# Spreading the softmax denominators with four bf16 matmuls on three exact parts in place of fp32 ones

## What was changed

The reciprocals are split by VectorE into bf16 parts: a rounded part, the rounded rest, and the rest of that. Each denominator stands on eight rows of `rden`, and a per-row factor (`part_sign`, 0 or -1) leaves one part on rows 0 and 1 of a head, the second on rows 2 and 3, the third on the others. `from_rows` becomes bf16 and has ones for all three. The split is a step of its own on VectorE, in slot 4, behind the last unit too; the spread waits for it. GpSimd builds the new constants at the start.

```diff
-        from_rows = sb("from_rows", [P, TB, P])
+        from_rows = sb("from_rows", [P, TB, P], BF16)
         rden = sb("rden", [P, 2, P])
+        rden_round = sb("rden_round", [P, P], BF16)
+        rden_rest = sb("rden_rest", [P, P])
+        rden_parts = sb("rden_parts", [P, 2, P], BF16)
+        part_sign = sb("part_sign", [P, 2])
...
-            chain(nc.gpsimd.affine_select(out=from_rows[:, :, :], in_=from_rows[:, :, :], compare_op=ALU.not_equal,
-                                          fill=1.0, base=0, pattern=[[-1, TB], [-LD, HG], [0, LD]],
-                                          channel_multiplier=1))
+            for part in range(3):
+                chain(nc.gpsimd.affine_select(out=from_rows[:, :, :], in_=from_rows[:, :, :], compare_op=ALU.not_equal,
+                                              fill=1.0, base=-TB * part, pattern=[[-1, TB], [-LD, HG], [0, LD]],
+                                              channel_multiplier=1))
+            chain(nc.gpsimd.memset(part_sign[:, :], -1.0))
+            for h in range(HG):
+                for i in range(2):
+                    chain(nc.gpsimd.memset(part_sign[h * LD:h * LD + TB * (i + 1), i:i + 1], 0.0))
...
+            def split_rden(u):
+
+                if u == 0:
+                    dve.wait_ge(s["consts"], 5)
+                dve.wait_ge(s["misc_free"], MISC[("den", u)] + 1)
+                chain(nc.vector.tensor_copy(rden_round[:, :], rden[:, u % 2, :]))
+                chain(nc.vector.scalar_tensor_tensor(rden_rest[:, :], rden_round[:, :], part_sign[:, 0:1], rden[:, u % 2, :],
+                                                     ALU.mult, ALU.add))
+                chain(nc.vector.tensor_copy(rden_round[:, :], rden_rest[:, :]))
+                nc.vector.scalar_tensor_tensor(rden_parts[:, u % 2, :], rden_round[:, :], part_sign[:, 1:2], rden_rest[:, :],
+                                               ALU.mult, ALU.add).then_inc(s["rden_parts_ready"], 1)
...
+                    if u >= 1 and t == 4:
+                        split_rden(u - 1)
             misc(("den", NU - 1))
+            split_rden(NU - 1)
...
-                    pe.wait_ge(s["misc_free"], MISC[("den", a)] + 1)
+                    pe.wait_ge(s["rden_parts_ready"], a + 1)
                     for j in range(TB):
-                        last = nc.tensor.matmul(pb[:, j * P:(j + 1) * P], from_rows[:, j, :], rden[:, a % 2, :],
+                        last = nc.tensor.matmul(pb[:, j * P:(j + 1) * P], from_rows[:, j, :], rden_parts[:, a % 2, :],
                                                 start=True, stop=True)
```

More of the change, by code:

```diff
@@ L157, in decoder_layer @@
                 "sums_begun sums_added",
-                "outputs_ready outputs_drained",
+                "outputs_ready outputs_drained rden_parts_ready",
                 "misc_full misc_free qhi_ready latT_hi_ready",
```

## The computation

```python
q_blhd = jnp.einsum('bld,dhk->blhk', x_bld, Wq)               # 16 heads of 64
latent_bll = jnp.einsum('bld,dc->blc', x_bld, Wkv_down)       # 32 wide
k_blhd = jnp.einsum('blc,chk->blhk', latent_bll, Wk_up)
v_blhd = jnp.einsum('blc,chk->blhk', latent_bll, Wv_up)
attn = jnp.einsum('bqhd,bkhd->bhqk', q_blhd, k_blhd) / 8
attn = jax.nn.softmax(jnp.where(mask, attn, neg_inf), axis=-1)
y_blhd = jnp.einsum('bhqk,bkhd->bqhd', attn, v_blhd)
return jnp.einsum('bqhd,hdo->bqo', y_blhd, Wout)
```

## The kernel as it stood

| | before |
|---|---|
| median of 3 runs | 509.79 us (508.94 to 510.86) |
| the profiled execution | 508.86 us, span 507.1 us |
| TensorE matmuls busy | 443.9 us, 88% of the span |
| VectorE busy | 337.0 us, 66% |
| ScalarE busy | 217.4 us, 43% |
| GpSimd busy | 262.5 us, 52% |
| mean granted TensorE clock | 0.946 of full speed |
| chain that ended last, by engine | TensorE 62%, VectorE 14%, GpSimd 7% |

### Its profile

The page is one execution under the profiler, slowest core; times in us unless marked ns, Lnnn a source line. Parts: engine busy times, 40 slices in busy tenths (PEclk is TensorE's granted clock), DMA queues, the critical chain, the costliest instruction groups (busy, mean ns, idle before and its releaser), DMA issues.

```text
span 507.1 us, 10821 instructions
## 1 busy us (share of the span) xinstructions
PE 443.9 (88%) x3647; PEld 338.4 (67%) x3662; DVE 337.0 (66%) x898; ACT 217.4 (43%) x420; POOL 262.5 (52%) x371
## 2 busy tenths in 40 slices
PE   5967979998999899999999758978658999999994
PEld 5444456665666576667665647757638999999764
DVE  6565547774877667776845377877557677667764
ACT  1414355552565445554733244553251444444350
POOL 8400637772777627775768046742574700370074
PEclk9965989999999999999999988998788999999998
DMA  8441232322133202222015900000012322342222
GB/s 304 172 101 39 54 73 67 72 58 64 33 71 78 58 22 63 67 68 88 1 40 164 368 6 1 1 1 1 21 53 78 116 80 69 89 126 70 59 72 74
DMA packets 36673, 38.57 MB, mean 76 GB/s; under 512 B 6444, under 2 KB 28236, under 8 KB 36108
## 3 DMA queue, kind: packets, MB, share of 16 engines
q1 hardware_dynamic: 34284, 30.67, 22.1%
q0 software_dynamic: 2336, 7.21, 4.2%
HBM read 14.57 MB, written 10.44 MB: 49 GB/s over the span
## 4 chain that ended last, share of the span: by engine, by line
PE 62%; DVE 14%; POOL 7%; SPq 6%; issue 5%; ACT 3%; DMA 3%; DVEq 0%; POOLq 0%; ACTq 0%
PE ps L1216 9%; PE ps L1194 9%; PE ps L1406 7%; PE ps L1395 7%; PE ps L1231 7%; SPq L324 5%; PE ps L1171 3%; PE ps L1145 3%; PE ps L1158 3%; POOL probT L539 3%; PE ps L1166 2%; PE ps L1323 2%; PE ps L1344 2%; DVE cstat L959 2%; DVE qlo L797 2%
## 5 line engine op out<-in xcount | busy, mean ns | idle before, releaser
L624 ACT ACTIVATE probT<-ps 128x1024 f32<-128x1024 f32 (+3 forms) x128 | 88.2, 702 | 74.2 <-PE ps L1216 73.9
L492 POOL TENSOR_SCALAR_AFFINE_SELECT probT<-probT 128x256 f32<-128x256 f32 x128 | 51.5, 405 | 108.3 <-ACT probT L624 108.1
L774 DVE CUSTOM_DVE_ANT_0 ps<-ps,c_V 128x384 f32<-128x384 f32 (+1 forms) x128 | 78.0, 643 | 17.8 <-PE ps L1194 17.7
L1216 PE MATMUL ps<-big,lstack 98*128 98x512 f32 (+3 forms) x256 | 74.3, 381 | 7.6 <-ACT probT L624 3.9
L1194 PE MATMUL ps<-lstack,big 96*128 96x128 f32 (+3 forms) x256 | 74.0, 389 | 2.7 <-DMA big<-qlo 2.6
L1216 PEld LDWEIGHTS ps<-big,lstack 98*128 98x128 f32 x256 | 43.0, 196 | 35.6 <-issue 28.9
L539 POOL DMA_INDIRECT probT<-y_slots,posi x32 | 30.7, 960 | 64.4 <-DMA y_slots<-ystage 55.2
L478 POOL TENSOR_TENSOR early<-probT 128x768 f32<-128x768 f32 x32 | 58.2, 1820 | 0.0
L1194 PEld LDWEIGHTS ps<-lstack,big 96*128 96x128 f32 x256 | 48.5, 208 | 6.2 <-DVE negm L774 3.7
L1395 PE MATMUL ps<-xslotT,f_upE 128*128 128x128 f32 x368 | 49.1, 277 | 3.1 <-DVE f_upE L1033 2.8
L1231 PE MATMUL ps<-probT,latent 128*32 128x128 f32 (+3 forms) x512 | 48.0, 447 | 0.7 <-POOL probT L492 0.7
(11 more groups left out here) (170 smaller groups left out, 784.0 us busy)
## 6 DMA issues: line engine op xcount, KB each, us to landing
big<-qhi SPq DMA_DIRECT2D x128, 64.0 KB, 2.0
big<-qlo SPq DMA_DIRECT2D x64, 64.0 KB, 2.0
x_slots<-probT POOLq DMA_DIRECT2D x2, 1472.0 KB, 9.0
xg<-x_slots SPq DMA_DIRECT2D x46, 64.0 KB, 1.9
y_slots<-ystage SPq DMA_DIRECT2D x46, 64.0 KB, 1.5
f_up<-in_wup SPq DMA_DIRECT2D x1, 2304.0 KB, 9.5
f_dn<-in_wdown SPq DMA_DIRECT2D x1, 2304.0 KB, 14.4
value_scratch<-c_V SPq DMA_DIRECT2D x8, 154.0 KB
```

Source lines behind the costliest of these rows:

```text
L492: nc.gpsimd.affine_select(out=probT[:, n % PIECES, :, 0:P], in_=probT[:, n % PIECES, :, 0:P], compare_op=ALU.is_ge, fill=0.0, base=0, patt ...
L624: nc.scalar.activation(probT[:, n % PIECES, :, 0:w], ps[:, 2 + 2 * (n % 2):4 + 2 * (n % 2), 0:w], ACT.Exp).then_inc(s["probs_ready"], 1)
L774: nc.vector.tensor_tensor_reduce(sc, sc, mask_add[:, L - w:L], -1.0, -2.0 * NEG, ALU.add, ALU.min, neg_max[:, u % 2, heads[0], j:j + 1]).t ...
L1216: last = nc.tensor.matmul(ps[:, bank, 0:w], lstack[:, b * L + i * P:b * L + (i + 1) * P], qstack[b % 2][:, h, i * P:L], start=True, stop=True)
```

## Expected

TensorE was taken to bound the attention loop, VectorE close behind. Gains of 3.6 us and 0.9 us, less about 0.2 us at the end, made 4.3 us off 509.8: 505.5 us, range 501.5 to 509.5.

## Timing with the edit

The kernel now needs 16.5% more time.

| | before | after |
|---|---|---|
| median | 509.61 us (4 runs) | 594.45 us (4 runs, 592.4 to 595.5) |
| ratio to before | | 1.1648, 95% interval 1.1609 to 1.1687 |
| span of the profiled execution | 507.1 us | 593.8 us |
| mean granted TensorE clock | 0.946 | 0.832 |
| from the first spread to the last | 207.1 us | 289.7 us |

The kernel is 16.5% slower. The last line of the table is worked out from the starts of the first and the last spread matmul (75.9 and 283.0 us before, 78.0 and 367.7 us after). It holds 82.6 of the 86.7 us by which the span grew, so the loss lies in the attention loop, 5.5 us on average in each of the 15 intervals between spreads. A run over 1.5% above the fastest of its kernel is left out of the ratios in this document, but not out of the medians.

A forecast was written before the change was run, and what follows sets the result against it.

The forecast's parts named there:

- TensorE paces the loop with VectorE close behind: In the attention loop of sixteen units, TensorE was taken to bound the kernel, with VectorE close behind.
- the spread shrinks by 0.6 us per unit: On TensorE, eight fp32 passes (0.89 us) become four bf16 matmuls (about 0.28 us), 9.8 us in all if all counted.
- 0.3 to 0.4 us of the saving: Behind the spread VectorE limits: 0.4 us for nine ordinary units (3.6 us), 0.3 us for three with query projections (0.9 us).
- the split takes 1.05 us and fits a hole of 1.38 us in VectorE: Four VectorE operations ahead of each spread, 17 us over the kernel, fit VectorE's idle time before the next slot's maxima.
- the worst case is 513 us: Strongest way to end slower: about 513 us for the kernel; slower by over 0.5% had chance 0.06.
- The forecast's rival: The split finds its hole occupied in most units, delaying maxima and spread half a microsecond each time; slower outcome's chance 0.06.

## Afterwards

### Why the prediction was wrong

**The main cause.** The kernel went from 509.6 to 594.5 us because VectorE's split of the reciprocals runs at the same time as GpSimd's running sums and is held up by them, and because TensorE's clock falls with the waits that this causes, within them or just behind. In one unit the four steps last 3.7 us (194.17 to 197.87 us) in place of 1.26 us; the second cast takes 1.71 us at its median and 0.226 us at its shortest. TensorE waits 37.3 us for the split over 16 units, and its granted clock, 1.00 (2.4 GHz) in the loop before, stands at 0.50 (1.2 GHz) for 130 us of the changed loop. With GpSimd's sums made to wait for the split, and nothing else changed, every cast took 0.23 us or less and the kernel 532.1 us; what is left over 509.6 us came with GpSimd's own wait of 38.4 us. With TensorE's wait filled by throwaway matmuls and the split as slow as ever, the clock stayed up but for one fall of 10 us, and the kernel took 549.2 us in one run. Of the 82.6 us lost between the first and the last spread, about 38 are thus the delay and about 44 the clock.

**That TensorE paces the loop with VectorE close behind: half right.** TensorE was busy for 97% of the time from 150 to 280 us, and the forecast let nearly half of what TensorE saves come through. With the bf16 spread alone and no split, the kernel took 508.4 us against 510.2 us, ratio 0.9973 with 1 inside the interval, and an ordinary unit took 11.7 us in both.

**That the spread shrinks by 0.6 us per unit: right as a price, wrong as a gain.** In the changed kernel four bf16 matmuls follow each other within 0.38 us. The forecast let 0.3 to 0.4 us of the saving through in twelve units, 4.5 us in all, because VectorE would take the rest. With the bf16 spread alone VectorE's waits took nearly all of it: its pauses inside a unit stayed at 1.37 and 0.32 us, and TensorE's waits for maxima went from 1.8 to 6.0 us between 150 and 280 us. That VectorE's pace is the limit there is read from this trace; no run tested it by itself.

**That the split takes 1.05 us and fits a hole of 1.38 us in VectorE, so that the spread starts no later: this is the step that failed.** The price itself was too small by a little, and by its own rows: two two-tensor steps of 0.29 us and two copies of 0.292 us make 1.16 us before any gap. Undisturbed, the four steps take 0.22, 0.35, 0.23 and 0.35 us, 1.15 us, or 1.26 us with the gaps (198.04 to 199.30 us in the kernel where the sums wait). But the hole in VectorE's line was read alone. In the timeline of before, GpSimd runs a running sum through most of the 1.38 us in front of 157.16 us, and the next one follows:

```profile
155.10 1.82 POOL L478 TENSOR_TENSOR early<-probT 128x768 f32<-128x768 f32 x1
157.26 1.82 POOL L478 TENSOR_TENSOR early<-probT 128x768 f32<-128x768 f32 x1
```

The prices came from instructions that no sum of GpSimd held up: the two-tensor step of 512 columns and the copy read from PSUM, and the step of 16 columns, with both inputs in SBUF, met no sum where it stands in the timeline (153.29 us). VectorE's maxima and the product with the spread take at least one operand from PSUM: a maximum of 384 columns took 0.55 us in the changed kernel at 198.40 us, in the middle of a sum of GpSimd, and 0.56 us at 32.81 us, where GpSimd did nothing. The casts have source and destination in SBUF. The Trainium skill, page SBUF — State Buffer, section Who interferes with whom, has VectorE's copies and casts between SBUF tensors, and its operations with two SBUF inputs, share a port pair with GpSimd that is held for a whole instruction. By that rule the split runs at the pace of the sums, and the traces agree: in the unit from 194 us on each cast ended 0.09 us behind the sum that it met, and a two-tensor step, with both inputs in SBUF, took up to 1.82 us in another unit.

**That the worst case is 513 us: too small by 81 us.** The forecast's rival had the split collide with other work of VectorE and cost half a microsecond per unit. It was 5.5 us per interval, about 2.6 us of delay and 2.9 us of slower matmuls, and nothing in the sum stood for the clock. In the kernel before, the clock was 1.00 from 80 to 280 us, where the longest pause of TensorE was 0.78 us. In the changed kernel TensorE paused for 2.19 us up to 198.02 us, the clock fell at about 199 us, and two score matmuls of 512 columns took 1.05 us at 202.35 us, where such a pair took 0.63 us before (160.41 us). The length of the pause does not settle it alone: with the bf16 spread and no split TensorE paused twice for 1.38 us, and the clock fell for 3.4 us behind the first (115.54 us) and stayed at 1.00 behind the second (174.87 us). The Trainium skill, page TensorE: Matmul & The Clock Gate, Part 1, describes half rate as the state that idleness leads to and activity ends. The kernel with the filled wait agrees, at a mean clock of 0.98 from the first spread to the last against 0.78 in the changed one.

### What to carry to other kernels

A hole in one engine's timeline is free only if the other engines leave it free: before work goes onto VectorE from SBUF to SBUF, look at what GpSimd runs in the same microseconds, and price each step at what is left of that instruction. Where TensorE runs at its full clock, a new wait in every unit can cost about twice the delay that it brings (here about 38 us of delay and 44 us of clock). An engine that is busy for 97% of a stretch is not yet one whose savings come through; look first at how much pause the next engine has left there (behind the spread 0.3 us per unit in this kernel, against 0.6 us saved).

### What was not expected of the hardware

- A VectorE cast of 128x128 from fp32 to bf16 that met a GpSimd sum of 128x768 took 1.71 us in place of 0.23, and 1.12 us where it began later in the sum; it ended 0.09 us behind the sum both times. GpSimd's sums took 1.81 to 1.84 us in the changed kernel and 1.81 to 1.83 us before, so only VectorE paid.
- The fall of the clock can come after the wait: behind one of 2.19 us it was still 1.00 for over 1 us of work, and then 0.50 for about 7 us in which TensorE was busy; in the next unit it fell within a wait of 2.73 us. Together the low stretches roughly double the cost of the waits: about 38 us of delay brought about 44 us of slower matmuls.
- More matmuls made the kernel faster: with 160 throwaway ones in the waits it went from 594.5 to 549.2 us (one run).
